# Another order of ScalarE's and VectorE's stages in a tile pipeline, and a projection with 41 rows padded to 128

## The chip, the core and the metric

The kernel runs on one core of one Trainium2 chip. The metric is device time in microseconds (us), the median of several runs. TensorE has two clock levels, 1.2 and 2.4 GHz; the profile's "granted clock" is 0.50 at the lower one and 1.00 at the upper one, and a mean in between over a stretch that holds both.

## What is computed

64 audio clips of 25 frames give 1600 tokens of 192 features. Cut to what matters here:

```python
h = tok(x)                       # DFT power, mel, log, then one linear map to 192
h = h + attn0(layernorm(h))      # ternary attention, 12 heads of 16
h = h + ffn0(layernorm(h))       # rmsnorm, 8-bit rounding, 192 -> 2 x 512,
                                 #   y = silu(gate) * up, rmsnorm, rounding, 512 -> 192
h = h + attn1(layernorm(h))      # softmax attention, 12 heads of 64; each head's output is
                                 #   weighted by a log probability from mean and variance over heads
h = h + moe(layernorm(h))        # rmsnorm, router, top-1 of 16 experts, 192 -> 768 -> 192
```

## The kernel before, in words

It is written engine by engine: each engine has its own in-order program, and semaphores tie them together. The 1600 tokens are 13 tiles of 125 rows (5 clips), the last of 100. There are four stages.

1. Head. Loads by SP; the spectrum (`spectrum`, L410), squares on ScalarE (L758), mel sums (`mel`, L417), logarithm (L763) into `logmel`, 41 rows: 40 mel bands and a row of ones for the bias. `w_all` (41 x 768) holds the fused weights: the embedding itself (L972) and the first q, k, v projection (L777). Then the first projection, L451: for each tile two matmuls with 41 rows of contraction, `logmel` as the weights (41 x 125) and half of `w_all` (41 x 384) streaming; ScalarE copies the results out (L782 to L785, recorded under the helper L751).
2. First attention (L456 to L513, `ternary`, `mask0`, `thresholds`, `add_attn0`).
3. The main pipeline: the FFN, the second attention, its norm and the router for all tiles. `pipeline(eng, stages, tiles)` runs steps s = 0 to 17 on every engine; in step s each listed stage works on tile s minus its lag, in the order of the list. The engine's order is that list and nothing else. A stage first waits for its inputs' semaphores, and an engine that waits lets nothing behind it pass.
4. Routing, and the experts over 28 slots of 128 tokens (`slot_pipeline`).

The stages of step s that the change and the prediction touch:

- TensorE (L667), in this order: `x2_turn`, `ffn_in` (L562, tile s-1), `qk1` (L532, s-2), `normed_turn` (L601, s-5), `probs_turn` (L572, s-3), `router_mm` (L618, s-5), `yq_turn` (L626, s-1), `scores1` (L635 and L644, s-2), `gated_turn` (L551, s-4), `ffn_out` (L663), `pv1` (L591, s-3), `project1` (L581, s-4), `v1` (L610, s-2), `xq_turn` (L542).
- ScalarE (L925): `gate_sigmoid` (L857, 858, 860, 861) makes the sigmoid of the gate in three steps and the scaled `up` factor; `dev_square` (L900) squares what POOL's `deviation` left; `log_var` (L828); `y_square` (L865) sums y squared; `qkT1_copy` (three copies, L751) empties the banks of `qk1`, which `probs_turn` then writes; `scale_row` (L885 and a copy) makes the normed row that `normed_turn` reads; `nT_copy` feeds `router_mm`.
- VectorE (L1282): `variance` (L1225, L1228; tile s-4), `silu` (L1151, 1154, 1156, 1157, 1160; tile s-1), `quantise_y` (L1169 to L1175; tile s-1), which ends in `yq`, the input of `yq_turn`; `gate_heads` (L1234 to L1240), and so on.
- POOL (L1408), unchanged: `scale_squares` (L1405; needs `variance`; tile s-4), then `powers("y")` (L1370; needs the end of `silu`; tile s-1), which `quantise_y` waits for, then three more reciprocal roots, `deviation` (L1399), `residual`, `add_bias`.

```python
pipeline(g, [(scale_squares, 4), (powers("y", 28), 1), (powers("quant", 26), 0),
             (powers("x2", 30), 1), (deviation, 3), (powers("h3", 32, 2), 4),
             (residual, 4), (add_bias, 1)], NT)
```

ScalarE's function tables are loaded by themselves ahead of L758 and L763, and by hand at L924.

Of the kernel before, what the change touches and what calls it, by code (L numbers as in the profile page):

```python
# [44 lines left out]
AUG = MELS + 1  # L45
WAVE = 400
WAVES = TOKENS // WAVE
ALL0 = 4 * DIM
# [62 lines left out]
def pipeline(eng, stages, tiles):  # L111


    top = max(lag for _, lag in stages)

    def step(s):
        for stage, lag in stages:
            if not isinstance(s, int) or 0 <= s - lag < tiles:
                stage(s - lag)

    for s in range(top + 1):
        step(s)
    with eng.Fori(top + 1, tiles) as s:
        step(s)
    for s in range(tiles, tiles + top):
        step(s)


def tile_of(t3, t):

    if isinstance(t, int):
        return t3[:, t, :]
    return t3[:, bass.ds(t, 1), :].rearrange("p a n -> p (a n)")


def build(nc, frames, consts, melT, dct, w_proj, w_qkv0, w_in, g_in, w_out0, g_out,
          w_qkv1, w_out1, b_out, ln_w, w_router, experts, out, rows_dram):
    ctx = ExitStack()
    with ctx:
# [5 lines left out]
        def sem(name):  # L145
            if name not in sems:
                sems[name] = ctx.enter_context(nc.semaphore(name))
            return sems[name]

        bank = [ctx.enter_context(nc.psum_tensor("bank0", [128, 512], F32))]  # L150
# [9 lines left out]
        def C(name, rows=128):  # L160
            a, b = CONST[name]
            return cst[0:rows, a:b]
# [27 lines left out]
        def carve(start):  # L190
            at = [start]

            def take(n, dt=F32, rows=128):
                words = n if dt is not BF16 else -(-n // 2)
                a = big[0:rows, at[0]:at[0] + words]
                at[0] += words
                assert at[0] <= 8 * PAIR
                return a if dt is F32 else a.bitcast(dt)[:, 0:n]
            return take, at

        EARLY = 6 * PAIR
        take, early_end = carve(0)
# [5 lines left out]
        melT_sb = take(MELS, rows=2 * BINS)  # L208
        dct_sb = take(AUG, rows=MFCC + 1)
        wproj_sb = take(DIM, rows=MFCC + 1)  # L210
        w_all = take(ALL0, rows=AUG)
        w_cent = take(DIM, rows=AUG)
        w_centT = take(2 * AUG, rows=KC).rearrange("p (c n) -> p c n", c=2)
        wq0 = take(2 * 3 * DIM, rows=KC).rearrange("p (c n) -> p c n", c=2)
        frame = take(TOKENS, rows=FRAME)
        power = take(TOKENS, rows=2 * BINS)
        logmel = take(NT * ROWS, rows=AUG)
        assert early_end[0] <= EARLY, early_end[0]

        take, _ = carve(EARLY)  # L220
# [13 lines left out]
        take, _ = carve(EARLY)  # L234
# [88 lines left out]
        def chain(eng, name, t=0, steps=0, first=0, own=None):  # L323


            n = [first]
            chains.append((name, n, first + own if own else steps))

            def link(ins):
                n[0] += 1  # L330
                ins.then_inc(sem(name), 1)
                eng.wait_ge(sem(name), t * steps + n[0] if steps else n[0])
            return link
# [13 lines left out]
        W_MEAN = scal[:, 28:29]  # L347
# [395 lines left out]
        def _(act):  # L743
# [6 lines left out]
            def copy(out_, in_):  # L750
                return act.activation(out_, in_, ACT.Copy)  # L751

            act.wait_ge(sem("in_const"), 16)
            act.wait_ge(sem("logmel_ones"), 1)

            def square(w):
# [17 lines left out]

            for half in range(2):
                act.wait_ge(sem("w_fused_mm"), half + 1)
                copy(w_all[:, DIM + half * 288:DIM + (half + 1) * 288], bank[5 + half][0:AUG, 0:288])\  # L777
                    .then_inc(sem("w_all"), 1)

            for t in range(NT):  # L780
# [133 lines left out]
            def softmax_exp(t):  # L914
                at_least(act, sem("probs_turned"), 3 * t)
                act.wait_ge(sem("rowmax"), t + 1)
                for n in range(HEADS):
# [4 lines left out]


            act.preload_act_table_set("natural_log_exp_and_others")  # L924
            pipeline(act, [(x2T_copy, 2), (dev_square, 4), (gate_sigmoid, 1), (log_var, 4),  # L925
                          (y_square, 1), (qkT1_copy, 2), (scale_row, 5), (nT_copy, 5),
                          (probsT_copy, 3), (yqT_copy, 1), (outT_copy, 4), (router_exp, 5),
                          (softmax_exp, 2), (vx_copy, 2), (xqT_copy, 0)], NT)

# [29 lines left out]
        def _(v):  # L959

            v.wait_ge(sem("in_const"), 16)
            for dst, src in ((ident16, "ident"), (tri16, "tri"), (ones16, "ones")):
# [6 lines left out]
                .then_inc(sem("colsum"), 1)  # L969
            link = chain(v, "w_step")  # L970
            v.wait_ge(sem("emb_mm"), 1)
            link(v.tensor_copy(w_all[:, 0:DIM], bank[7][0:AUG, 0:DIM]))  # L972
            link(v.tensor_reduce(W_MEAN[0:AUG, :], w_all[:, 0:DIM], AX.X, ALU.add))
            link(v.tensor_scalar(W_MEAN[0:AUG, :], W_MEAN[0:AUG, :], 1.0 / DIM, None, ALU.mult))
            v.tensor_scalar(w_cent, w_all[:, 0:DIM], W_MEAN[0:AUG, :], None, ALU.subtract)\
                .then_inc(sem("w_cent"), 1)
            v.sem_inc(sem("w_all"), 1)
            v.wait_ge(sem("wsum_mm"), 1)
# [294 lines left out]
            def router_prob(t):  # L1273
# [5 lines left out]

            v.memset(row[:, :], 0.0).then_inc(sem("vx_ones"), 1)  # L1280
            v.wait_ge(sem("vx_ones"), 2)
            pipeline(v, [(variance, 4), (silu, 1), (quantise_y, 1), (gate_heads, 4),  # L1282
                          (router_max, 5), (quantise, 0), (hidden_scales, 0),
                          (router_prob, 5), (row_max, 2), (product, 3), (add_ffn_norm, 1),
                          (mean_heads, 3), (add_attn1_norm, 4)], NT)
# [78 lines left out]
        @block.gpsimd  # L1364
        def _(g):
            def powers(name, a, n=1):

                def stage(t):
                    g.wait_ge(sem(name + "_var"), t + 1)
                    g.tensor_tensor(small[0:ROWS, a + n:a + 2 * n], small[0:ROWS, a:a + n],  # L1370
                                    C("minus_half", ROWS)[:, 0:n], ALU.pow)\
                        .then_inc(sem(name + "_rsqrt"), 1)
                return stage

            g.memset(logmel, 1.0).then_inc(sem("logmel_ones"), 1)
            g.wait_ge(sem("in_const"), 16)
            g.wait_ge(sem("var0"), 1)
            g.tensor_tensor(rstd0[:, :], var0[:, :],
                            C("minus_half", ROWS)[:, 0:1].to_broadcast([ROWS, NT]), ALU.pow)\
                .then_inc(sem("rstd0"), 1)  # L1380


            prod3 = prod.rearrange("p (h d) -> p h d", h=HEADS)
            dev3 = dev.rearrange("p (h d) -> p h d", h=HEADS)

            def add_bias(t):

                g.wait_ge(sem("x2"), t + 1)
                g.tensor_tensor(tile_of(h, t), tile_of(h, t), boutb[:, :], ALU.add)\
                    .then_inc(sem("h2_biased"), 1)  # L1390

            def residual(t):
                g.wait_ge(sem("x3"), t + 1)
                g.tensor_tensor(h3, tile_of(h, t), h3, ALU.add).then_inc(sem("residual"), 1)

            def deviation(t):

                g.wait_ge(sem("mean"), t + 1)
                g.tensor_tensor(dev3, prod3, mean64[:, :].unsqueeze(1).to_broadcast([ROWS, HEADS, D1]),  # L1399
                                ALU.subtract).then_inc(sem("dev"), 1)  # L1400

            def scale_squares(t):

                g.wait_ge(sem("ivar"), t + 1)
                g.tensor_tensor(dev3, dev3, ivar64[:, :].unsqueeze(1).to_broadcast([ROWS, HEADS, D1]),  # L1405
                                ALU.mult).then_inc(sem("scaled"), 1)
# [6 lines that stand above are left out]
            g.wait_ge(sem("onehot"), 2)  # L1413
            for p in range(4):
                g.memset(slot_rows[p], 0.0).then_inc(sem("rows_zero"), 1)
            g.wait_ge(sem("rows_zero"), 4)
            g.wait_ge(sem("slots"), 1)
            g.wait_ge(sem("row_stored"), 16 * NT)

            def gather(s):  # L1420
                if s >= 4:
                    g.wait_ge(sem("y_slots"), s - 3)
                g.indirect_dma_start(slot_rows[s % 4], None, rows_dram,  # L1423
                                     bass.IndirectOffsetOnAxis(ap=slot_i[:, s:s + 1], axis=0),
                                     bounds_check=TOKENS - 1, oob_is_err=False)\
                    .then_inc(sem(f"rows_in{s % 4}"), 16)

            for s in range(4):
                gather(s)
            for s in range(NS):  # L1430
                if s + 4 < NS:
                    gather(s + 4)
                g.wait_ge(sem("y_slots"), s + 1)
                g.indirect_dma_start(out_rows, bass.IndirectOffsetOnAxis(ap=slot_i[:, s:s + 1], axis=0),
                                     y_out[s % 2], None,
                                     bounds_check=TOKENS - 1, oob_is_err=False)\
                    .then_inc(sem(f"y_stored{s % 2}"), 16)
            for p in range(2):
                g.wait_ge(sem(f"y_stored{p}"), 8 * NS)
# [56 lines left out]
```

## Time and profile before

| | |
|---|---|
| runs, median (lowest to highest) | 733.3 us (730.04 to 734.96) |
| the profiled execution, its own time | 740.41 us |
| its span, first to last instruction | 738.5 us |
| mean granted clock over the span | 0.79 |
| PE, DVE, ACT, POOL busy | 551.7, 418.9, 309.8, 156.5 us |
| first projection, L451 | 24.8 to 54.3 us |
| main pipeline | about 165 to 576 us |

Two views show what bounds a stretch. The busy table by stretches gives each engine's busy time and the granted clock. The timeline of one engine gives for each group of instructions its start, its length (of the whole group), its shape and count, and in brackets how long the engine sat idle before it and which instruction ended that.

### The profile page before, as it was taken

To read this page: it belongs to the slowest core of one execution; us is meant where nothing else is said; L and a number is where in the kernel's file an instruction comes from. 1 tells how busy PE (TensorE), PEld (TensorE's weight loads), DVE (VectorE), ACT (ScalarE), POOL (GpSimd) and SP (SyncE) were. 2 spreads that over 40 slices of the span, in tenths; PEclk is the share of its full clock that TensorE was granted. 3 is DMA by queue.
4 is the path that set the end of the run, shared out by engine and by line. 5 is a ranking of instruction groups with operands and counts; after the bars stand their busy time and mean duration, and the time that the engine had idled before them with its cause. 6 is when DMAs were issued, how large, how long until landed. Compare 5 with 4: busy or idle time off the path is not lost.

```text
span 738.5 us, 11746 instructions
## 1 busy us (share of the span) xinstructions
PE 551.7 (75%) x3642; PEld 463.9 (63%) x3643; DVE 418.9 (57%) x985; ACT 309.8 (42%) x691; POOL 156.5 (21%) x170
## 2 busy tenths in 40 slices
PE   5992433542998979878779779779874269999995
PEld 1441223541866968767767767767864159999995
DVE  3347997985346674777777777775544621111110
ACT  2442566002364452554554554564431034444440
POOL 0001000001012030331331231231122124444442
PEclk9755555555586785999999999999976569999998
DMA  8300000019600000000000000000000442200000
GB/s 219 96 2 0 0 0 0 0 47 431 290 1 1 0 1 14 1 13 12 0 12 12 0 12 12 1 13 13 13 12 13 160 159 73 71 28 3 0 0 0
DMA packets 8007, 32.05 MB, mean 43 GB/s; under 512 B 2748, under 2 KB 5362, under 8 KB 6767
## 3 DMA queue, kind: packets, MB, share of 16 engines
q1 hardware_dynamic: 4846, 27.62, 10.7%
q0 software_dynamic: 3136, 4.13, 2.0%
q8 instruction: 13, 0.21, 0.1%
q14 instruction: 12, 0.09, 0.0%
HBM read 31.14 MB, written 5.68 MB: 50 GB/s over the span
## 4 chain that ended last, share of the span: by engine, by line
PE 46%; DVE 21%; issue 17%; POOL 7%; ACT 5%; DMA 2%; DVEq 1%; ACTq 0%; POOLq 0%; SPq 0%
PE bank L734 8%; PE bank L718 5%; PE bank L451 4%; PE bank L532 4%; PE bank L723 3%; POOL small L1370 3%; PE bank L591 3%; PE bank L508 3%; PE bank L644 3%; PE bank L610 3%; ACT big L751 2%; DVE var L1225 2%; POOL heads_mem L1399 2%; PE bank L581 2%; POOL heads_mem L1405 2%
## 5 line engine op out<-in xcount | busy, mean ns | idle before, releaser
L751 ACT ACTIVATE big<-bank 96x250 f32<-96x250 f32 (+8 forms) x223 | 106.3, 516 | 200.5 <-PE bank L551 47.3
L1370 POOL TENSOR_TENSOR small<-small,cst 125x1 f32<-125x1 f32 (+1 forms) x52 | 32.0, 615 | 346.4 <-DVE small L1126 167.2
L532 PEld LDWEIGHTS bank<-big,w_mem 96*128 96x128 f32 x624 | 81.6, 214 | 2.9 <-ACT big L751 1.3
L532 PE MATMUL bank<-big,w_mem 96*128 96x125 f32 x624 | 81.7, 297 | 1.0 <-ACT big L751 1.0
L1357 DVE SCALAR_TENSOR_TENSOR w_mem<-bank,w_mem 128x192 f32<-128x192 f32 x28 | 11.7, 418 | 105.0 <-PE bank L734 105.0
L734 PE MATMUL bank<-big,w_mem 128*128 x336 | 61.8, 334 | 0.0
L918 ACT ACTIVATE big<-bank,nmax 125x125 f32<-125x125 f32 x156 | 41.4, 397 | 36.4 <-DVE nmax L1199 36.4
L734 PEld LDWEIGHTS bank<-big,w_mem 128*128 128x128 f32 x336 | 53.9, 190 | 3.3
L951 ACT ACTIVATE w_mem<-bank 128x384 f32<-128x384 f32 x56 | 24.4, 488 | 73.1 <-PE bank L723 72.9
L591 PE MATMUL bank<-big 125*125 125x65 f32 x312 | 41.1, 294 | 8.8 <-ACT big L751 8.8
L591 PEld LDWEIGHTS bank<-big 125*125 125x125 f32 x312 | 39.6, 209 | 10.9 <-issue 10.9
L1423 POOL DMA_INDIRECT w_mem<-rows_dram,slot_i x28 | 28.8, 1030 | 75.5 <-DVE w_mem L1357 63.4
L718 PE MATMUL bank<-w_mem,h_mem 128*128 128x128 f32 x336 | 43.7, 281 | 0.0
L610 PE MATMUL bank<-w_mem,big 96*125 96x384 f32 x104 | 41.7, 549 | 1.3 <-DVE heads_mem L1210 1.3
L718 PEld LDWEIGHTS bank<-w_mem,h_mem 128*128 128x128 f32 x336 | 41.0, 197 | 0.4 <-issue 0.2
L751 ACT ACTIVATE h_mem<-big 128x1152 f32 x28 | 32.6, 1164 | 19.1 <-issue 18.7
L644 PEld LDWEIGHTS bank<-big 64*125 64x125 f32 x312 | 34.8, 206 | 6.9 <-PE bank L635 6.9
L601 PE MATMUL bank<-cst,row 125*96 125x125 f32 x26 | 7.4, 379 | 42.1 <-ACT row L885 42.1
L508 PE MATMUL bank<-big 125*125 (+1 forms) x156 | 23.4, 268 | 20.3 <-DVE h_mem L1102 16.6
L644 PE MATMUL bank<-big 64*125 64x125 f32 x312 | 37.5, 300 | 0.7
L581 PE MATMUL bank<-wo,big 128*125 128x192 f32 x156 | 35.0, 384 | 0.9 <-ACT big L751 0.9
L508 PEld LDWEIGHTS bank<-big 125*125 125x125 bf16 x156 | 21.1, 183 | 22.6 <-issue 18.8
(247 smaller groups left out, 1061.1 us busy)
## 6 DMA issues: line engine op xcount, KB each, us to landing
big<-in_experts SPq DMA_DIRECT2D x8, 2304.0 KB, 16.9
rows_dram<-row SPq DMA_DIRECT2D x13, 219.7 KB
w_mem<-in_w_qkv SPq DMA_DIRECT2D x1, 1728.0 KB, 16.2
big<-in_w_in SPq DMA_DIRECT2D x1, 768.0 KB, 8.2
big<-in_frames SPq DMA_DIRECT2D x4, 156.2 KB
cst<-in_consts SPq DMA_DIRECT2D x1, 597.5 KB, 5.5
wo<-in_w_out SPq DMA_DIRECT2D x1, 576.0 KB, 16.6
w_mem<-rows_dram,slot_i POOLq DMA_INDIRECT x28, 2.1
```

The costliest lines, as they stand in the source:

```text
L451: pe.matmul(bank[4 * (t % 2) + half][0:ROWS, 0:2 * DIM], logmel[:, t * ROWS:(t + 1) * ROWS], w_all[:, half * 2 * DIM:(half + 1) * 2 * DIM] ...
L508: mm = pe.matmul(o, signs[half][:, n * ROWS:(n + 1) * ROWS], v[:, head * D0:(head + 1) * D0], start=True, stop=True)
L532: mm = pe.matmul(bank[5 + j // 4][:, (j % 4) * ROWS:(j % 4 + 1) * ROWS], w1[:, c, j * 128:(j + 1) * 128], x2T[:, c, :], start=(c == 0), st ...
L581: mm = pe.matmul(bank[2][0:ROWS, 0:DIM], outT[:, c * ROWS:(c + 1) * ROWS], wo1[:, c, :], start=(c == 0), stop=(c == 5))
L591: mm = pe.matmul(bank[3 + head // 6][0:ROWS, (head % 6) * 65:(head % 6 + 1) * 65], probsT[:, n * ROWS:(n + 1) * ROWS], vx[:, head, :], sta ...
L610: mm = pe.matmul(bank[3 + half][0:ROWS, 0:384], x2T[:, c, :], w1[:, c, 2 * INNER + half * 384:2 * INNER + (half + 1) * 384], start=(c == 0 ...
L644: return pe.matmul(bank[5 + n // 4][0:ROWS, (n % 4) * ROWS:(n % 4 + 1) * ROWS], qkT1[p:p + 64, j * ROWS:(j + 1) * ROWS], qkT1[p:p + 64, (6 ...
L718: pe.matmul(h_at(f), held[p % 2][:, f * 128:(f + 1) * 128], xT[:, 0:SLOTS], start=(f < 2), stop=False)
L734: mm = pe.matmul(bank[5 + p % 2][:, 0:DIM], hidT[p % 2][:, at * SLOTS:(at + 1) * SLOTS], big[:, bass.ds(own + (FF + REST + f * DIM), DIM)] ...
L751: return act.activation(out_, in_, ACT.Copy)
L918: ins = act.activation(probs[:, n * ROWS:(n + 1) * ROWS], bank[5 + n // 4][0:ROWS, (n % 4) * ROWS:(n % 4 + 1) * ROWS], ACT.Exp, bias=nmax[ ...
L1370: g.tensor_tensor(small[0:ROWS, a + n:a + 2 * n], small[0:ROWS, a:a + n], C("minus_half", ROWS)[:, 0:n], ALU.pow)\
```

## The change

On ScalarE `gate_sigmoid` and `scale_row` come first, `dev_square` and `log_var` later; on VectorE `silu` comes ahead of `variance`. `w_all` and `logmel` get 128 rows, the added ones of `w_all` zero and those of `logmel` one, so the products are the same; a memset on POOL makes the zeros, and two waits see to its being done. A table set is loaded by hand at the start of ScalarE's program.

```diff
-        w_all = take(ALL0, rows=AUG)
+        w_all = take(ALL0)
-        logmel = take(NT * ROWS, rows=AUG)
+        logmel = take(NT * ROWS)
...
+            act.preload_act_table_set("natural_log")
             act.wait_ge(sem("in_const"), 16)
+            act.wait_ge(sem("w_all_zero"), 1)
             act.wait_ge(sem("logmel_ones"), 1)
...
-            pipeline(act, [(x2T_copy, 2), (dev_square, 4), (gate_sigmoid, 1), (log_var, 4),
-                          (y_square, 1), (qkT1_copy, 2), (scale_row, 5), (nT_copy, 5),
+            pipeline(act, [(x2T_copy, 2), (gate_sigmoid, 1), (scale_row, 5), (dev_square, 4),
+                          (y_square, 1), (qkT1_copy, 2), (nT_copy, 5), (log_var, 4),
                           (probsT_copy, 3), (yqT_copy, 1), (outT_copy, 4), (router_exp, 5),
                           (softmax_exp, 2), (vx_copy, 2), (xqT_copy, 0)], NT)
...
+            v.wait_ge(sem("w_all_zero"), 1)
+            link(v.tensor_copy(w_all[0:AUG, 0:DIM], bank[7][0:AUG, 0:DIM]))
...
-            pipeline(v, [(variance, 4), (silu, 1), (quantise_y, 1), (gate_heads, 4),
+            pipeline(v, [(silu, 1), (variance, 4), (quantise_y, 1), (gate_heads, 4),
...
+            g.memset(w_all, 0.0).then_inc(sem("w_all_zero"), 1)
             g.memset(logmel, 1.0).then_inc(sem("logmel_ones"), 1)
```

The other lines of the diff write `w_all[0:AUG, ...]` where `w_all[:, ...]` stood.

## Rows read from the trace of the kernel before

**Rows 1.** The page's second part: granted clock in 40 slices of 18.5 us.

```profile
PEclk9755555555586785999999999999976569999998
```

**Rows 2.** Busy time by stretches, first projection: engines, then granted clock, DMA share, GB/s.

```profile
24.80:29.30 4.50, 4.45 (x14) 2.64 (x15) 2.31 (x7) 2.85 (x9) 0.00 (x0) 0.99 0.26 99
29.30:54.30 25.00, 24.95 (x40) 12.41 (x38) 12.03 (x31) 10.21 (x30) 0.00 (x0) 0.50 0.01 1
```

**Rows 3.** Timeline of the head: start, length, instruction, idle time before it.

```profile
0.74 1.45 POOL L1375 MEMSET big<- 41x1625 f32 x1 [0.29 <-POOLq L1450]
...
11.37 1.28 ACT L758 ACT_TABLE_LOAD   x1 [11.22 <-PE bank L410]
...
13.32 1.53 PE L417 MATMUL bank<-big 102*40 102x400 f32 x2 [0.41 <-ACT big L758]
```

**Rows 4.** Waits summed from 261 to 514 us: total, times, longest.

```profile
PE bank L601 <- ACT row L885: 28.2, 9, 3.4
```

**Rows 5.** Timeline of PE, one tile of the main pipeline.

```profile
377.80 1.07 PE L562 MATMUL bank<-win,big 96*125 96x512 bf16 x4 [0.97 <-ACT big L751]
...
387.55 0.64 PE L601 MATMUL bank<-cst,row 125*96 125x125 f32 x2 [3.32 <-ACT row L885]
...
391.11 0.38 PE L626 MATMUL bank<-ident,big 125*128 125x125 bf16 x4
...
405.26 1.07 PE L562 MATMUL bank<-win,big 96*125 96x512 bf16 x4 [0.97 <-ACT big L751]
```

**Rows 6.** Timeline of ACT, the same tile.

```profile
379.15 0.84 ACT L900 ACTIVATE heads_mem<-heads_mem 125x768 f32<-125x768 f32 x1 [1.21 <-POOL heads_mem L1399]
...
381.93 0.63 ACT L861 ACTIVATE big<-big 125x512 f32<-125x512 f32 x1
...
385.00 0.63 ACT L865 ACTIVATE big<-big 125x512 f32<-125x512 f32 x1 [2.20 <-DVE big L1154]
...
385.63 1.52 ACT L751 ACTIVATE big<-bank 128x500 f32<-128x500 f32 x3
387.04 0.46 ACT L885 ACTIVATE row<-row,small 125x192 f32<-125x192 f32 x1
```

**Rows 7.** Timeline of DVE, the same tile.

```profile
380.44 1.51 DVE L1225 TENSOR_REDUCE var<-heads_mem 125x64 f32<-125x768 f32 x1
...
383.12 1.86 DVE L1154 TENSOR_TENSOR big<-big 125x512 f32<-125x512 f32 x1
...
387.22 0.21 DVE L1169 TENSOR_SCALAR small<-small 125x1 f32<-125x1 f32 x1 [0.74 <-POOL small L1370]
...
388.44 0.43 DVE L1174 TENSOR_SCALAR big<-big 125x512 bf16<-125x512 f32 x1
```

**Rows 8.** Timeline of POOL, the same tile.

```profile
382.62 1.81 POOL L1405 TENSOR_TENSOR heads_mem<-heads_mem,ivar 125x768 f32<-125x768 f32 x1 [0.76 <-DVE ivar L1228]
386.56 0.55 POOL L1370 TENSOR_TENSOR small<-small,cst 125x1 f32<-125x1 f32 x1 [2.14 <-DVE small L1160]
```

**Rows 9.** Busy time by stretches around three pauses of PE; columns as in rows 2.

```profile
271.75:295.25 23.50, 22.36 (x97) 20.48 (x98) 12.58 (x36) 7.95 (x24) 1.45 (x3) 0.50 0.04 11
...
305.30:306.90 1.60, 0.03 (x1) 0.04 (x1) 0.82 (x4) 1.57 (x5) 0.55 (x1) 1.00 0.00 0
306.90:313.00 6.10, 6.04 (x55) 5.39 (x56) 5.33 (x17) 2.60 (x6) 0.66 (x1) 1.00 0.01 3
384.25:387.50 3.25, 0.00 (x0) 0.00 (x0) 2.41 (x6) 2.49 (x6) 0.72 (x2) 1.00 0.00 0
387.75:391.00 3.25, 3.25 (x17) 3.25 (x17) 3.08 (x7) 1.85 (x5) 0.00 (x0) 0.50 0.00 0
```

**Rows 10.** Timeline of PE, an earlier tile, with the clock at 0.50 for long.

```profile
262.63 1.08 PE L562 MATMUL bank<-win,big 96*125 96x512 bf16 x4 [0.90 <-ACT big L751]
...
276.11 0.58 PE L626 MATMUL bank<-ident,big 125*128 125x125 bf16 x4
...
298.86 1.07 PE L562 MATMUL bank<-win,big 96*125 96x512 bf16 x4 [0.97 <-ACT big L751]
```

More of the change, by code:

```diff
@@ L776, in _ @@
                 act.wait_ge(sem("w_fused_mm"), half + 1)
-                copy(w_all[:, DIM + half * 288:DIM + (half + 1) * 288], bank[5 + half][0:AUG, 0:288])\
+                copy(w_all[0:AUG, DIM + half * 288:DIM + (half + 1) * 288], bank[5 + half][0:AUG, 0:288])\
                     .then_inc(sem("w_all"), 1)
@@ L971, in _ @@
             v.wait_ge(sem("emb_mm"), 1)
-            link(v.tensor_copy(w_all[:, 0:DIM], bank[7][0:AUG, 0:DIM]))
-            link(v.tensor_reduce(W_MEAN[0:AUG, :], w_all[:, 0:DIM], AX.X, ALU.add))
+            v.wait_ge(sem("w_all_zero"), 1)
+            link(v.tensor_copy(w_all[0:AUG, 0:DIM], bank[7][0:AUG, 0:DIM]))
+            link(v.tensor_reduce(W_MEAN[0:AUG, :], w_all[0:AUG, 0:DIM], AX.X, ALU.add))
             link(v.tensor_scalar(W_MEAN[0:AUG, :], W_MEAN[0:AUG, :], 1.0 / DIM, None, ALU.mult))
-            v.tensor_scalar(w_cent, w_all[:, 0:DIM], W_MEAN[0:AUG, :], None, ALU.subtract)\
+            v.tensor_scalar(w_cent, w_all[0:AUG, 0:DIM], W_MEAN[0:AUG, :], None, ALU.subtract)\
                 .then_inc(sem("w_cent"), 1)
```

## The prediction

> **What bounds the kernel now.** I read the granted clock first. The page's slices show TensorE at the lower level from slice 2 to slice 10 and dips later [rows 1]. The busy table of the first projection shows why slice 2 is low: PE works 4.45 of 4.5 us at 0.99, and then 24.95 of 25.0 us at 0.50 [rows 2]. It never pauses, and yet the clock fell; what it did before the fall were L451's matmuls with 41 of 128 rows. So 25 us of the path run at 1.2 GHz. In the head before it, PE waits 0.41 us for a square that stands behind a table load [rows 3].
>
> In the main pipeline the sum of waits comes next: PE waited for L885 (`scale_row`) 9 times in 9 tiles, 28.2 us in all [rows 4]. The timelines of one tile show the period: `ffn_in` ends at 378.87, and one period later at 406.33, so 27.46 us a tile [rows 5]. I call the end of `ffn_in` F. PE ends `qk1` at F+5.4 and stands until F+8.7, because ScalarE comes to `scale_row` only behind `y_square` and the three copies [rows 6], and `y_square` waits for VectorE's y. That y is late because `variance` stands ahead of `silu` and because L1154 took 1.86 us: it began at 383.12 and ended 0.55 us after POOL's L1405, which ran from 382.62 to 384.43 beside it [rows 7, 8]. The pause also costs clock: 1.00 in the pause, 0.50 for the 3.25 us after it [rows 9]. Seven tiles show this; one earlier tile fell at a like pause and stayed at 0.50 for 23.5 us [rows 9], and took 36.2 us from F to F [rows 10].
>
> **The change, part by part.** The sum is made against the profiled execution's 740.4 us (span 738.5 and 1.9 around it). The median of the runs shown, 733.3, is 7.1 below that, about what the one long tile holds over the others (8.8). In the sum that tile has a term of its own, so nothing is taken off for it again.
>
> *Padding.* The fast part of L451 takes 4.45/14 = 0.318 us a record, the slow part 24.95/38 (52 records less 14; 40 are listed as two are cut by the edge) = 0.657 [rows 2]. If the clock stays up with 128 rows, 38 x 0.339 = 12.9 us go. Nothing else is late then: ScalarE's copies and VectorE's statistics kept up in the fast stretch, with 2.85 and 2.31 us busy of 4.5. The bounds are 0 and 12.9. I take 12.9, since every stretch at 1.00 that PE fills after it has matmuls of 64 rows or more, and only the 41-row one fell while full. The new memset is 768 columns against 1625 in 1.45 us, so 0.7 us (estimate), done by about 3 us; its first reader comes after the table load at 11.37 [rows 3]. Without that cover it would cost 0.7.
>
> The Trainium skill (TensorE: Matmul & The Clock Gate, "🎯 Why this matters for your kernels") says that a TensorE kept busy without gaps keeps its full clock. By it L451's fall would have nothing to do with its rows and the padding would give 0; the trace does not agree, since the engine had no gap when it fell. That result is a rival below.
>
> *Table load by hand.* Two loads go from the head to the idle start. Only the first is on the path, for the 0.41 us that PE waits. Between 0 and 0.41 I take 0.4 [rows 3].
>
> *The two orders.* No DMA is moved, and no wait of SP changes. I go through one tile from F.
> - ScalarE. The sigmoid starts at F instead of behind `dev_square`, whose end is F+1.1. From there it takes 2.6 (379.99 to 382.56), so it ends at F+2.7; `scale_row` 0.46 and its copy, taken as half of that, end at F+3.5; `dev_square` 0.84: F+4.3; `y_square` with its sum 0.73 (385.00 to 385.73): F+5.1; the three copies 1.5: F+6.6; `nT_copy`, taken as 0.4: F+7.0 [rows 6].
> - VectorE. `silu` now meets the sigmoid: L1154 from F+2.8. POOL's L1405 no longer runs beside it, so I take 0.7 instead of 1.86 (bounds: the 0.55 that it needed once POOL was done, and 1.86): F+3.5. The rest of `silu` ends 1.4 later, but its last step waits for `y_square`: F+5.3. Only then `variance`: 2.2 from its start to POOL's start (380.44 to 382.62), so `scale_squares` runs from F+7.5 to F+9.3 [rows 7, 8].
> - POOL. Here is the new wait. POOL's list has `scale_squares` ahead of `powers("y")`. Before, `scale_squares` was long done when y's variance came, and `powers("y")` started at 386.56, that is F+7.7. Now y's variance is there at F+5.3, but POOL waits for `ivar` and works on it until F+9.3. `powers("y")` follows to F+9.9, and `quantise_y` starts at F+10.0 (F+8.35 before) and gives `yq` 1.65 later, at F+11.7 instead of F+10.0 [rows 7, 8]. Behind the waiting `quantise_y` stand `gate_heads` and all else on VectorE.
> - TensorE. `normed_turn` goes at F+5.4, `probs_turn` follows the copies to F+7.2, `router_mm` follows `nT_copy` to F+7.7. Then comes `yq_turn`. Before, PE reached it at F+12.2 and found `yq` ready [rows 5]; now it arrives at F+7.7 and waits until F+11.7. The old pause of 3.3 us is gone, and one of 4.0 us stands in its place. Behind it wait `scores1`, `gated_turn`, `pv1`, `project1`, `v1`, and so the next F.
>
> What does that pause cost? The start of the second half is 0.5 us earlier (F+11.7 against F+12.2). From `yq_turn` to the next F it is 15.2 us with the clock up (391.11 to 406.33) [rows 5] and 23.8 in the tile that had lost it (276.11 to 299.93) [rows 10]. So a tile takes 26.9 us or 35.5, against 27.5. Which one holds turns on whether the clock falls in the pause, and on how fast it comes back. All pauses of 3.3 us and more in the pipeline were followed by a fall; one of 1.6 us was not [rows 9]. After the old pause came the turns L601 and L572, in which the clock rose again after some 3.3 us (seven tiles). The new pause comes after these. What follows it is `yq_turn`, `scores1`, `gated_turn` and `pv1`, and in the one tile that ran them at 0.50 the clock rose only with `project1`/`v1`, at 295 [rows 9, 10]. I take 35.5, nearest to that row.
>
> Steps 4 to 13 have both `scale_squares` and `yq_turn`. In step 4 the clock is low already from the fill and the pause is covered by a slow `qk1` (nothing changed); step 5 is the long tile, 36.2 to 35.5; steps 6 to 13 gain 8.0 each, 64. The drain (no `silu`) has `scale_row` a little earlier: 1 us off, between 0 and 4.
>
> Sum: 740.4 - 12.9 - 0.4 + 64 - 0.7 - 1 = 789.4, so 789 us. If two or three tiles escape or the slow ones take 1 us more or less, it is 765 to 805.
>
> **The rivals.**
> 1. The clock stays up (the other side: faster). Its place is the pause ahead of `yq_turn`, its price 8.6 us a tile, and it decides at a pause nearer to the 1.6 us that kept the clock than to 3.3. For it: the walk above adds a dozen small terms, and each tile has one pause as before. Against: the order on POOL makes the 4.0. A tile is then 26.9: steps 6 to 13 give -0.6 each, -4.8; step 5 gives -9.3; 740.4 - 12.9 - 0.4 - 4.8 - 9.3 - 1 = 712.0.
> 2. The clock falls but is back as soon as today. For it: seven of eight falls in the steady tiles were short. Against: what ended them now lies ahead of the pause. 3.25 us at half clock cost 1.6: a tile takes 28.5, +1.0 in eight steps and -7.7 in step 5: 740.4 - 13.3 + 8.0 - 7.7 - 1 = 726.4, so 0.9% under the median.
> 3. Padding doesn't keep the clock, as zeros add no work or rows are not what counted, with the forecast otherwise: 789 + 13 = 802.
>
> **How the numbers follow.** Forecast 0.50, rival 1 0.26, rival 2 0.17, rival 3 0.07. The time is the forecast's, 789. The range from 710 to 803 takes in rivals 1 and 2 with the forecast; about 0.15 is left out, of rival 3 and the ends. The forecast's own range is 765 to 805. A measurement of this kernel tells about 1% from no change (runs lie within 0.4% of their median), here 726 to 741. Faster: rival 1 and a third of rival 2, 0.31. Same: the rest of rival 2, 0.11. Slower: forecast and rival 3, with what lies between, 0.58.
>
> **What would show it.** Right: L451 in about 17 us at 1.00; PE's L626 waits some 4 us for L1174 in ten steps, and L601 hardly at all for L885; POOL's L1370 behind `silu` starts right at the end of L1405; L1154 near 0.7 us; from F to F 35 us, with 0.50 through L644 and L591. Wrong: if L451 falls to 0.50 again, the padding's term; if L626 waits under 2 us, the walk over POOL; if it waits 4 us and L644 still takes 2.55 us, the clock's term, and the time is rival 1's or 2's.

## The result and the profile after

| | before | after |
|---|---|---|
| median of the runs on one chip, us | 734.13 (730.04 to 735.52, 4 runs) | 788.59 (786.32 to 792.15, 4 runs) |
| ratio after to before | | 1.0756 [1.0695, 1.0818] |
| profiled execution, us | 740.4 | 787.6 |
| its span, us; mean granted clock | 738.5; 0.79 | 785.5; 0.752 |

The changed kernel is 7.6% slower. Ratios, here and below, are against runs of the kernel before on the same chip. Some executions of a kernel run 1 to 2% longer than the rest at a lower granted clock; the ratios leave these out, and the profiled execution of the kernel before is one of them, so that the two spans differ by 47.0 us and the medians by 54.5.

Its code lines sit two to four lower than before (L885 is L887, L1154 is L1157, L1174 is L1177, L1370 is L1373, L1405 is L1409); TensorE's lines up to L663 are the same.

The granted clock of the page after, in slices of 19.6 us, stands against [rows 1]:

```profile
PEclk9965555555987685968768596775975559999999
```

Slices 0 and 1 are up now, and the middle of the row is lower. Stretches after, by busy time of PE, PEld, DVE, ACT, POOL, then granted clock, DMA share, GB/s. The first is the first projection (against [rows 2]), the others lie around one pause of a main step (against [rows 9]):

```profile
23.50:40.75 17.25, 17.07 (x52) 9.64 (x52) 12.68 (x35) 12.99 (x40) 0.00 (x0) 1.00 0.10 38
361.25:365.00 3.75, 0.03 (x1) 0.03 (x2) 1.60 (x6) 0.75 (x2) 1.91 (x2) 1.00 0.00 0
365.50:382.25 16.75, 16.30 (x72) 15.00 (x71) 9.19 (x28) 4.81 (x17) 1.16 (x2) 0.50 0.04 13
382.75:391.50 8.75, 7.78 (x53) 6.12 (x52) 5.04 (x12) 5.04 (x11) 3.60 (x4) 1.00 0.00 0
```

L451 is done in 17.07 us with the clock up. In the main pipeline TensorE stands still for 4 us, and what it does next it does for 16.75 us at 1.2 GHz. Waits summed from 260 to 520 us (against [rows 4]):

```profile
POOL heads_mem L1409 <- DVE ivar L1231: 46.2, 8, 6.4
...
PE bank L626 <- DVE big L1177: 32.0, 8, 4.0
...
DVE small L1172 <- POOL small L1373: 20.0, 8, 2.5
```

L601's wait for `scale_row` is gone from the list; L626 (`yq_turn`) has taken its place with 4.0 us each time. TensorE's timeline of one step after (against [rows 5, 10]):

```profile
352.68 1.07 PE L562 MATMUL bank<-win,big 96*125 96x512 bf16 x4 [0.97 <-ACT big L751]
...
360.46 0.51 PE L618 MATMUL bank<-router,big 96*125 96x16 f32 x4
364.97 0.39 PE L626 MATMUL bank<-ident,big 125*128 125x125 bf16 x4 [4.00 <-DVE big L1177]
...
366.53 4.72 PE L644 MATMUL bank<-big 64*125 64x125 f32 x24
...
373.73 5.28 PE L591 MATMUL bank<-big 125*125 125x65 f32 x24 [0.40 <-ACT big L751]
378.80 3.98 PE L581 MATMUL bank<-wo,big 128*125 128x192 f32 x12
382.62 2.75 PE L610 MATMUL bank<-w_mem,big 96*125 96x384 f32 x8
...
386.66 1.07 PE L562 MATMUL bank<-win,big 96*125 96x512 bf16 x4 [0.97 <-ACT big L751]
```

F, the end of `ffn_in`, is at 353.75 and 387.73: 33.98 us a step. L644 takes 4.72 us where it takes 2.55 with the clock up, L591 5.28 for 2.80. At the end of L581 the clock comes back, and L610 runs at full speed. The other engines in the same step (against [rows 7, 8]):

```profile
356.58 0.69 DVE L1157 TENSOR_TENSOR big<-big 125x512 f32<-125x512 f32 x1 [0.66 <-ACT big L863]
...
358.70 1.48 DVE L1228 TENSOR_REDUCE var<-heads_mem 125x64 f32<-125x768 f32 x1
...
360.85 1.80 POOL L1409 TENSOR_TENSOR heads_mem<-heads_mem,ivar 125x768 f32<-125x768 f32 x1 [5.76 <-DVE ivar L1231]
362.61 0.55 POOL L1373 TENSOR_TENSOR small<-small,cst 125x1 f32<-125x1 f32 x1
363.27 0.21 DVE L1172 TENSOR_SCALAR small<-small 125x1 f32<-125x1 f32 x1 [2.50 <-POOL small L1373]
...
364.49 0.43 DVE L1177 TENSOR_SCALAR big<-big 125x512 bf16<-125x512 f32 x1
```

y's variance is there by 358.8, but POOL is bound to do L1409 (`scale_squares`) ahead of it and waits for `ivar` until 360.8. `powers("y")` (L1373) starts right behind L1409, and `yq` is ready at 364.92, F+11.2.

Where the 47.0 us between the two spans come from, by TensorE's timelines of both (a step goes from its F to the next one; the steps before are those of one execution):

| stretch | change, us | predicted |
|---|---|---|
| to the end of L451 | -13.6 (L451 -12.3, head -1.3) | -13.3 |
| from there to F of step 4 | -4.4 | 0 |
| step 4 | +6.1 (27.4 to 33.5) | 0 |
| step 5 | -2.3 (36.2 to 33.9) | -0.7 |
| steps 6 to 12 | +49.5 (26.9 to 33.98 each) | +56 |
| step 13 | +7.1 (26.4 to 33.55) | +8 |
| drain | +1.6 | -1 |
| routing and experts (from L677) | +3.0 | 0 |

### The profile page after: what moved, and what is told of

Same layout as the page of the kernel before. It is cut to its first block, busy times and chain, and to the rows that moved or that the text cites. A ratio compares the mean times of both kernels' runs of the same rounds, so it can differ in the third digit from the quotient of the medians.

```text
span 785.5 us, 11755 instructions
## 1 busy us (share of the span) xinstructions
PE 585.2 (74%) x3642; PEld 503.4 (64%) x3643; DVE 408.6 (52%) x985; ACT 303.9 (39%) x690; POOL 156.5 (20%) x171
## 4 chain that ended last, share of the span: by engine, by line
PE 38%; issue 25%; DVE 19%; POOL 9%; ACT 4%; DMA 3%; DVEq 1%; POOLq 0%; ACTq 0%; SPq 0%
PE bank L734 7%; PE bank L718 5%; PE bank L591 3%; POOL small L1373 3%; PE bank L644 3%; PE bank L723 3%; POOL heads_mem L1409 3%; PE bank L508 3%; POOL heads_mem L1403 2%; PE bank L532 2%; PE bank L451 2%; DMA w_mem<-rows_dram,slot_i 2%; DVE mean L1221 2%; PE bank L610 2%; PE bank L581 1%
## 5 line engine op out<-in xcount | busy, mean ns | idle before, releaser
L751 ACT ACTIVATE big<-bank 96x250 f32<-96x250 f32 (+8 forms) x223 | 102.9, 513 | 277.9 <-PE bank L551 81.2
L1373 POOL TENSOR_TENSOR small<-small,cst 125x1 f32<-125x1 f32 (+1 forms) x52 | 31.9, 614 | 353.6 <-DVE small L1129 165.3
L532 PEld LDWEIGHTS bank<-big,w_mem 96*128 96x128 f32 x624 | 76.6, 203 | 2.7 <-ACT big L751 1.3
L532 PE MATMUL bank<-big,w_mem 96*128 96x125 f32 x624 | 76.8, 286 | 1.0 <-ACT big L751 1.0
L591 PE MATMUL bank<-big 125*125 125x65 f32 x312 | 63.6, 395 | 6.1 <-ACT big L751 6.1
L591 PEld LDWEIGHTS bank<-big 125*125 125x125 f32 x312 | 61.7, 308 | 9.3 <-issue 9.3
L1360 DVE SCALAR_TENSOR_TENSOR w_mem<-bank,w_mem 128x192 f32<-128x192 f32 x28 | 11.7, 418 | 105.1 <-PE bank L734 105.1
L644 PEld LDWEIGHTS bank<-big 64*125 64x125 f32 x312 | 53.5, 303 | 9.5 <-PE bank L635 9.5
L644 PE MATMUL bank<-big 64*125 64x125 f32 x312 | 57.0, 403 | 0.7
L920 ACT ACTIVATE big<-bank,nmax 125x125 f32<-125x125 f32 x156 | 41.4, 399 | 35.9 <-DVE nmax L1202 35.9
L581 PE MATMUL bank<-wo,big 128*125 128x192 f32 x156 | 48.8, 496 | 0.9 <-ACT big L751 0.9
L581 PEld LDWEIGHTS bank<-wo,big 128*125 128x125 f32 x156 | 45.1, 311 | 1.3 <-ACT big L751 1.3
L626 PE MATMUL bank<-ident,big 125*128 125x125 bf16 x52 | 6.3, 258 | 48.7 <-DVE big L1177 48.7
L751 ACT ACTIVATE h_mem<-big 128x1152 f32 x28 | 32.6, 1164 | 19.1 <-issue 18.7
L610 PE MATMUL bank<-w_mem,big 96*125 96x384 f32 x104 | 38.9, 519 | 1.3 <-DVE heads_mem L1213 1.3
```

What stands on the lines that cost most here:

```text
L532: mm = pe.matmul(bank[5 + j // 4][:, (j % 4) * ROWS:(j % 4 + 1) * ROWS], w1[:, c, j * 128:(j + 1) * 128], x2T[:, c, :], start=(c == 0), st ...
L581: mm = pe.matmul(bank[2][0:ROWS, 0:DIM], outT[:, c * ROWS:(c + 1) * ROWS], wo1[:, c, :], start=(c == 0), stop=(c == 5))
L591: mm = pe.matmul(bank[3 + head // 6][0:ROWS, (head % 6) * 65:(head % 6 + 1) * 65], probsT[:, n * ROWS:(n + 1) * ROWS], vx[:, head, :], sta ...
L610: mm = pe.matmul(bank[3 + half][0:ROWS, 0:384], x2T[:, c, :], w1[:, c, 2 * INNER + half * 384:2 * INNER + (half + 1) * 384], start=(c == 0 ...
L644: return pe.matmul(bank[5 + n // 4][0:ROWS, (n % 4) * ROWS:(n % 4 + 1) * ROWS], qkT1[p:p + 64, j * ROWS:(j + 1) * ROWS], qkT1[p:p + 64, (6 ...
L920: ins = act.activation(probs[:, n * ROWS:(n + 1) * ROWS], bank[5 + n // 4][0:ROWS, (n % 4) * ROWS:(n % 4 + 1) * ROWS], ACT.Exp, bias=nmax[ ...
```

## The experiments

The theory under test: the padding saves its 13 us by holding the clock in L451; the two orders cost some 60 us, as POOL's list makes `yq` late, TensorE stands 4.0 us ahead of `yq_turn`, and the clock falls there and stays down for half a step. The rival of most weight: the clock is a bystander, and a step is long since its chain of waits is longer.

**The two halves apart.** `pad_only` is the changed kernel with both orders put back; `orders_only` is the kernel before with the two new orders.

```
-pipeline(act, [(x2T_copy, 2), (gate_sigmoid, 1), (scale_row, 5), (dev_square, 4),
-               (y_square, 1), (qkT1_copy, 2), (nT_copy, 5), (log_var, 4),
+pipeline(act, [(x2T_copy, 2), (dev_square, 4), (gate_sigmoid, 1), (log_var, 4),
+               (y_square, 1), (qkT1_copy, 2), (scale_row, 5), (nT_copy, 5),
...
-pipeline(v, [(silu, 1), (variance, 4), (quantise_y, 1), (gate_heads, 4),
+pipeline(v, [(variance, 4), (silu, 1), (quantise_y, 1), (gate_heads, 4),
```

> The changed kernel with both stage orders put back; the 128 rows and the table load by hand stay. My theory (41 rows let the clock fall, 128 hold it, whatever the added rows hold): L451 takes 17 us at 1.00 instead of 29.4, the head about 1 us less, the pipeline as in the kernel before, 27.4 us a tile: 718 to 723 us. Rival (a TensorE that never stops holds its clock, so rows are not the cause; or zeros add nothing): L451 falls to 0.50 again, 732 to 735 us.

> The kernel before with the two new stage orders and nothing else. My theory (the orders alone cost some 69 us): L451 29 us at 0.50, TensorE waits 4.0 us for yq in every full tile, 34 us from one end of ffn_in to the next, 798 to 805 us. Rival (the slow tiles come of where the pipeline happens to start, 14 us earlier in the changed kernel): tiles of 27 to 29 us, 735 to 750 us.

`pad_only` took 717.08 us (715.83 to 728.97, 4 runs), ratio 0.9786 [0.9754, 0.9819]; `orders_only` 800.08 us (798.86 to 801.3, 2 runs), ratio 1.0936 [1.0893, 1.0979]. L451's two stretches in `orders_only`, columns as above:

```profile
24.80:29.30 4.50, 4.21 (x13) 2.49 (x14) 2.07 (x5) 2.87 (x9) 0.00 (x0) 1.00 0.26 100
29.30:53.00 23.70, 23.70 (x39) 12.14 (x38) 11.59 (x31) 10.04 (x29) 0.00 (x0) 0.51 0.01 2
```

L451 in `pad_only`:

```profile
24.00:42.00 18.00, 17.07 (x52) 9.63 (x52) 13.01 (x36) 13.71 (x40) 0.00 (x0) 1.00 0.09 34
```

With 41 rows L451 falls again, with the orders old or new; with 128 it holds, with the orders new or old. Padding gains 2.1%, 1 us better than the theory's range; the orders lose 9.4%, as expected.

**How many rows?** `pad64` is the kernel before with both operands at 64 rows, set by the changed kernel's memset and with its two waits; the orders and the table loads are the old ones.

```
-        w_all = take(ALL0, rows=AUG)
+        w_all = take(ALL0, rows=64)
...
-        logmel = take(NT * ROWS, rows=AUG)
+        logmel = take(NT * ROWS, rows=64)
```

> The kernel before with both operands of the first projection at 64 rows (41 and 23 of zeros) in place of 41; nothing else is changed. If the clock follows the number of rows in use, 64 rows lie between the 41 that ran at 0.50 of the clock and the 128 that ran at 1.00. Theory: 64 is still low: the projection falls back to 0.50 and takes 29 us, 730 to 735 us as before. Rival: 64 rows hold the clock as 128 did, 17 us at 1.00, 715 to 721 us. In between (a fall some way through it): 722 to 729 us.

Its two runs took 716.4 and 728.8 us, too far apart for a total, but the stage decides. L451 in its profile:

```profile
25.25:42.50 17.25, 17.06 (x52) 9.47 (x52) 12.99 (x36) 13.09 (x40) 0.00 (x0) 1.00 0.06 24
```

17.06 us at 1.00: the rival holds, and my theory that 64 rows would be too few fell. 64 rows do all that 128 do here, and as neither the orders nor the table loads were changed, it is the rows that hold the clock.

**POOL's order.** `pool_swap` is the changed kernel with `powers("y")` ahead of `scale_squares`.

```
-pipeline(g, [(scale_squares, 4), (powers("y", 28), 1), (powers("quant", 26), 0),
+pipeline(g, [(powers("y", 28), 1), (scale_squares, 4), (powers("quant", 26), 0),
```

> The changed kernel with one more swap: on POOL the root for y stands ahead of the scaling of the squares. My theory (yq is late because POOL's list holds the root behind a stage that waits for variance): yq comes at F+9.1 instead of F+11.7, TensorE's pause shrinks from 4.0 to about 1.4 us, like the one of 1.6 us that kept the clock; the clock stays at 1.00 and a tile takes 24.7 to 26.5 us: 695 to 715 us. Rival 1 (the clock falls with any pause at that place): pause 1.4 us but 0.50 through L644 and L591, tile 31 to 33 us, 765 to 785 us. Rival 2 (yq is late for another reason): nothing changes, 788 us.

767.67 us (767.10 to 769.95, 4 runs), ratio 1.0491 [1.0463, 1.0518]: the size that I gave was missed by 50 us, and the first rival's time and step came, at a longer pause than it named. All engines of one step:

```profile
387.34 1.80 POOL L1409 TENSOR_TENSOR heads_mem<-heads_mem,ivar 125x768 f32<-125x768 f32 x1 [1.45 <-DVE ivar L1231]
...
387.78 1.65 DVE L1175 TENSOR_SCALAR big<-big,small 125x512 f32<-125x512 f32 x1
389.46 0.43 DVE L1177 TENSOR_SCALAR big<-big 125x512 bf16<-125x512 f32 x1
...
389.95 0.39 PE L626 MATMUL bank<-ident,big 125*128 125x125 bf16 x4 [2.49 <-DVE big L1177]
```

The pause shrank from 4.00 to 2.49 us and not to 1.4, since L1409 now runs beside L1175, which takes 1.65 us for its usual 0.49. And 2.49 us was enough: the clock fell in all steps and was back after 13.5 or 17 us; a step took 30.9 to 32.6 us. So POOL's order makes 1.5 us of the pause of 4.0, but a shorter pause in this place costs nearly as much.

**The pause filled.** `fill_pause` and `fill_all` put 30 and 48 matmuls on other data ahead of the wait for `yq`. They add work; the computation is complete.

```
             def yq_turn(t):
+                for _ in range(48):
+                    pe.matmul(bank[2][:, 256:256 + DIM], wout16[:, 0, 0:128], wout16[:, 1, :],
+                              start=True, stop=True)
                 pe.wait_ge(sem("yq"), t + 1)
```

> The changed kernel with 30 matmuls of 128 rows and 192 columns, whose result nobody reads, ahead of TensorE's wait for yq; the computed values stay the same. They take about 3.7 us and should fill the pause and add nothing else. My theory (of the 7 us a tile nearly all is the clock that the pause loses, hardly any the wait itself): yq comes no sooner, but the clock stays at 1.00 and a tile takes 27 us: 715 to 725 us. Rival (the wait itself costs, by all that is queued behind it): a tile stays at 34 us, 785 to 792 us.

> The changed kernel with 48 matmuls on other data (128x192, bf16, results not read) ahead of the wait for yq in place of the 30 that left 1.5 us of it; they add work and leave nothing out. Theory (the fall of the clock is what costs, and the 1.5 us that stayed idle is why some steps still fell with 30): the pause of 4.0 us is full, no step falls, each takes 26.4 to 27 us: 710 to 722 us. Rival (the falls that were left with 30 have another cause, such as the mix of the matmuls behind): some steps still take 32 us, 735 to 745 us. Second rival (the dummy matmuls themselves lengthen the path, as TensorE comes late to yq_turn): all steps alike, 28 us or more, 725 us or more with the clock up.

With 30: 740.71 us (740.47 to 740.94, 2 runs), ratio 1.0125 [1.0091, 1.0159], above the range of the theory and far from the rival's. They took 2.63 us, and 1.5 us of pause was left, after which some steps fell and others did not. Five rows of TensorE's timeline, `yq_turn` and the `ffn_in` behind it:

```profile
339.74 1.07 PE L562 MATMUL bank<-win,big 96*125 96x512 bf16 x4 [0.97 <-ACT big L754]
352.05 0.39 PE L629 MATMUL bank<-ident,big 125*128 125x125 bf16 x4 [1.53 <-DVE big L1180]
372.19 1.07 PE L562 MATMUL bank<-win,big 96*125 96x512 bf16 x4 [0.97 <-ACT big L754]
384.50 0.39 PE L629 MATMUL bank<-ident,big 125*128 125x125 bf16 x4 [1.52 <-DVE big L1180]
398.66 1.07 PE L562 MATMUL bank<-win,big 96*125 96x512 bf16 x4 [0.97 <-ACT big L754]
```

Two steps with the same pause took 32.45 us (the clock fell at 354.0) and 26.47 us (it did not). With 48: 723.22 us (722.87 to 723.56, 2 runs), ratio 0.9891 [0.9834, 0.9947], 1.2 us above the theory's range. Its main pipeline as one stretch, and a step of TensorE's timeline:

```profile
260.00:517.00 257.00, 237.44 (x1974) 211.34 (x1973) 184.32 (x466) 136.56 (x377) 68.40 (x75) 1.00 0.03 9
```

```profile
467.41 1.08 PE L562 MATMUL bank<-win,big 96*125 96x512 bf16 x4 [0.90 <-ACT big L754]
...
475.56 4.12 PE L624 MATMUL bank<-wout 128*128 128x192 bf16 x48
479.80 0.39 PE L629 MATMUL bank<-ident,big 125*128 125x125 bf16 x4
...
480.89 2.55 PE L647 MATMUL bank<-big 64*125 64x125 f32 x24
```

257 us without a fall, at 26.4 to 26.8 us a step. `yq` is as late as in the changed kernel, TensorE does 4.1 us of useless work in each step, and the kernel is 65 us faster than the changed one (788.59 - 723.22). This settles it: with `yq` just as late and the clock up, a step is no longer than the 27.4 us of the kernel before, and the clock that falls at the pause costs the 65. The wait is still paid at its length. From the start of `yq_turn` to the next F it is 15.2 us where the clock stays up (in `fill_all`, in all but one step of `pad_only`, and in the steps of `row_early` below that held it) and 22.8 after the change; so a later `yq_turn` makes the step longer by as much.

**Other work in the pause.** `pe_swap` puts `scores1` ahead of `yq_turn` on TensorE's list of the changed kernel.

```
...
-                          (probs_turn, 3), (router_mm, 5), (yq_turn, 1), (scores1, 2),
+                          (probs_turn, 3), (router_mm, 5), (scores1, 2), (yq_turn, 1),
...
```

> The changed kernel with one edit on TensorE's list: scores1 stands ahead of yq_turn, so its matmuls run where TensorE waited 4.0 us for yq. Theory (the step is long because TensorE pauses ahead of yq_turn and the clock comes back only 17 us later): a wait of 0 to 1 us is left ahead of yq_turn, the clock stays at its upper level through scores1 and pv1 or comes back within 6 us, a step takes 26 to 28 us in place of 34.0: 710 to 730 us. Rival 1 (the pause only moves, because the later yq makes gated_turn or ffn_out wait as long, and the clock falls there): a new wait of 2.5 us or more behind scores1, a step of 31 to 34 us: 765 to 790 us. Rival 2 (the new order is slow for another reason than the pause): about 785 us with no wait over 1 us on TensorE.

743.24 us (742.37 to 745.37, 4 runs), ratio 1.0167 [1.0113, 1.022]: between the theory and rival 1, both missed. From 260 to 520 us TensorE waited:

```profile
PE bank L551 <- DVE heads_mem L1243: 17.4, 9, 1.9
```

The pause ahead of `yq_turn` is gone. One of 1.9 us ahead of `gated_turn` (L551) has come, as `gate_heads` stands behind the late `quantise_y` on VectorE. The clock fell within 2.5 us behind it in each step and was back after 6.75 or 10 us; a step took 28.5 to 30.2 us.

**ScalarE's order alone.** `act_alone` keeps ScalarE's new order and the padding, with VectorE's old order (the diff is that of `pad_only` for VectorE alone).

> The changed kernel with VectorE's old order (variance ahead of silu); ScalarE keeps the new one. Theory: log_var behind y_square and nT_copy no longer holds the gates back on VectorE, but qk1's copies wait on ScalarE for y_square, so a pause of 4 to 6 us stands ahead of probs_turn in place of 4.0 us ahead of yq_turn; the clock falls there, the turns that follow it bring it back as they do today within about 4 us, a step takes 28 to 30 us: 725 to 745 us. Rival (what decides is that there is a pause of over 2 us at all, wherever it stands): the clock stays down for 15 us or more, 31 to 35 us a step: 765 to 795 us.

768.74 us (768.54 to 768.93, 2 runs), ratio 1.0513 [1.0454, 1.0572]. TensorE's waits from 260 to 520 us:

```profile
PE bank L572 <- ACT big L751: 39.1, 9, 4.4
```

The pause of 4.3 us ahead of `probs_turn` is as expected; the time lies with the rival, though not as it said. Steps of some 35.8 and 29.1 us took turns: after one pause the clock stayed at 0.50 for 20.5 us, after the next for 6.75. So my rule that the turns bring it back soon, which seven steps of the kernel before had shown, holds for half of the steps here. VectorE's new order alone wasn't tried: `log_var`, ahead of `y_square` on ScalarE's old list, would wait for a variance that stands behind `silu`, and `silu` waits for `y_square`.

**A smaller pause, and none.** `row_early` is padding with three stages of ScalarE's old list in the opposite order; `row_scores` adds `pe_swap`'s edit.

```
...
-                          (y_square, 1), (qkT1_copy, 2), (scale_row, 5), (nT_copy, 5),
+                          (scale_row, 5), (qkT1_copy, 2), (y_square, 1), (nT_copy, 5),
...
```

> Padding, VectorE's old order, and on ScalarE's list scale_row and qkT1_copy moved ahead of y_square, where their inputs are ready; against padding alone (717 us, a pause of 3.3 us ahead of normed_turn in each step of about 27.2 us, after which the clock is back 3.3 us later) the pause ahead of normed_turn should go. Theory (a pause of 2 us or more that stands right ahead of yq_turn and scores1 brings the clock down for long): TensorE now comes to yq_turn about 7.9 us after the end of ffn_in, yq is there 10.0 us after it as in padding alone, so a new pause of 2.0 to 2.5 us stands ahead of yq_turn, the clock falls in it and stays low through scores1 and pv1, a step takes 29 to 33 us: 735 to 775 us, slower than padding alone though its pause is a third shorter. Rival (the shorter pause is what counts): 25 to 26 us a step, 695 to 712 us.

> As row_early, and scores1 ahead of yq_turn on TensorE's list. Theory: scores1 fills TensorE from 7.9 to 11.2 us after the end of ffn_in, yq (10.0 us) is there by then, gate_heads (12.4 us) makes gated_turn wait 0.8 us, under the waits that have brought the clock down; the clock stays up in the full steps, a step takes TensorE's own 22.3 us with the short waits of today, 23 to 24.5 us: 675 to 700 us, faster than both kernels. Rival 1 (VectorE's chain sets the step then: quantise_y and gate_heads come late against a shorter step): a wait of 1.5 to 3 us ahead of gated_turn, the clock falls in some steps as with scores1 moved in the changed kernel, 27 to 30 us: 715 to 745 us.

`row_early` took 748.35 us (746.09 to 750.61, 2 runs), ratio 1.0216 [1.009, 1.0341]: slower than padding alone, as the theory had it. Rows of TensorE's timeline:

```profile
314.15 1.07 PE L562 MATMUL bank<-win,big 96*125 96x512 bf16 x4 [0.97 <-ACT big L751]
324.44 0.39 PE L626 MATMUL bank<-ident,big 125*128 125x125 bf16 x4 [1.70 <-DVE big L1177]
338.60 1.07 PE L562 MATMUL bank<-win,big 96*125 96x512 bf16 x4 [0.97 <-ACT big L751]
...
369.84 1.07 PE L562 MATMUL bank<-win,big 96*125 96x512 bf16 x4 [0.97 <-ACT big L751]
380.13 0.39 PE L626 MATMUL bank<-ident,big 125*128 125x125 bf16 x4 [1.70 <-DVE big L1177]
...
400.26 1.07 PE L562 MATMUL bank<-win,big 96*125 96x512 bf16 x4 [0.97 <-ACT big L751]
```

The same pause of 1.70 us, in the same place: 24.45 us a step where the clock held, 30.42 where it fell (at 381.75, for 13.5 us). The pause is 1.6 us shorter than that of `pad_only`, but stands ahead of work through which the clock came back late.

`row_scores` took 704.12 us (701.56 to 713.63, 5 runs), ratio 0.961 [0.9531, 0.9688]: the fastest kernel of the study, 1.8% under padding alone by the two ratios, though 4 us above the theory's range. TensorE's timeline in the profile, of the run of 713.6 us:

```profile
376.93 2.85 PE L610 MATMUL bank<-w_mem,big 96*125 96x384 f32 x8 [0.50 <-DVE heads_mem L1213]
...
381.07 1.07 PE L562 MATMUL bank<-win,big 96*125 96x512 bf16 x4 [0.97 <-ACT big L751]
...
389.75 0.61 PE L618 MATMUL bank<-router,big 96*125 96x16 f32 x4 [0.42 <-ACT big L751]
...
394.99 0.86 PE L551 MATMUL bank<-cst,heads_mem 125*128 125x125 f32 x6 [0.46 <-DVE heads_mem L1243]
...
406.34 1.07 PE L562 MATMUL bank<-win,big 96*125 96x512 bf16 x4 [0.97 <-ACT big L751]
```

Full steps take 23.9 to 25.3 us where the clock held, three of them 25.3 and not 23 to 24.5, and 29.8 and 30.1 in the two where it fell: no pause over 1 us is left, but the 22.3 us that I took for TensorE's own did not count the new waits of 0.4 to 0.5 us for ScalarE and VectorE.

**The old pause filled.** `pad_fill` is padding with both old orders and 38 such matmuls ahead of `normed_turn`, behind a wait for `h3_centred`, which was long there.

> Padding with both old orders, and 38 matmuls on other data (128x192, bf16, 3.3 us, results not read) ahead of the wait for normed; they add work and leave nothing out. Theory: the pause of 3.3 us is full, so the clock does not fall in the full steps; the 3.3 us at half clock that followed each pause gave a loss of 1.6 us, so a step takes 25.3 to 25.8 us in place of 27.2: 698 to 706 us. Rival (the fall in this place costs nothing, as the waits behind it take it up): 714 to 720 us.

Two runs took 705.1 and 719.3 us, which settles no total; in the profile (the run of 719.3) full steps took 25.4 to 26.2 us where the clock held, against the theory's 25.3 to 25.8 and 27.3 with padding alone, and 27.0 to 27.5 in the three where it fell all the same.

## Why the prediction was right, and where it was not

The time (789.0 against 788.6) came out closer than its steps did; errors in them cancelled, which is luck. Against the spans the sum is 2.0 us off (49.0 for 47.0).

- **What bounds the kernel before**: right. `pad_only` takes away L451's fall and gains 2.1%; the clock, not the number of matmuls, is what both halves of the change act on.
- **Padding**: 12.9 forecast, 12.3 measured in L451 with 17.07 us at 1.00. That rival 3 (zero rows don't hold the clock) fails is shown by `pad_only` against `orders_only`. The Trainium skill (TensorE: Matmul & The Clock Gate, "🎯 Why this matters for your kernels") has a TensorE without gaps keep its clock; L451 with 41 rows was busy for 23.70 of 23.70 us at 0.51 in `orders_only`, so the trace does not agree.
- **The walk through the engines**: right in its order and nearly in its sizes. `yq` at F+11.2 (forecast 11.7), TensorE at `yq_turn` at F+7.2 (7.7), pause 4.00 (4.0), L1157 0.69 us (0.7), L1373 right behind L1409. The cause that it named, POOL's list, makes 1.5 us of the 4.0, as `pool_swap` shows; of the 2.5 that stay there, 1.2 come with the slower L1175.
- **What the pause costs**: that the clock falls and is back late is right, and `fill_all` shows it as the cause; rivals 1 and 2 fail on the falls, eight out of eight between 260 and 520 us. The size was off: 35.5 us a step from the one long step of before, 33.98 measured. `yq` came 0.5 us sooner, and from `yq_turn` to the next F it took 22.8 us and not 23.8, as the clock was back 17.5 us after `yq_turn` began, at the end of `project1`, and not after 19.4. Steps 6 to 13 took 271.4 us for the 284 forecast, but before the change they had taken 214.8 and not the 220 of the sum, so they cost 56.6 and not 64.
- **Step 4, "nothing changed"**: wrong by 6.1 us. The prediction had the clock low from the fill there. In the profile before it had been up again from 210.5 to 226.75 us and fell beside a wait of 1.3 us ahead of `v1` (L610) in step 3, and the slow `qk1` (L532) that followed covered the pause. After, the same wait brought no fall, and the pause was 4.48 us long. Rows of TensorE's timeline, two of before and two of after:

```profile
227.64 5.48 PE L610 MATMUL bank<-w_mem,big 96*125 96x384 f32 x8 [1.32 <-DVE heads_mem L1210]
...
236.10 10.44 PE L532 MATMUL bank<-big,w_mem 96*128 96x125 f32 x48
```

```profile
213.19 2.85 PE L610 MATMUL bank<-w_mem,big 96*125 96x384 f32 x8 [1.32 <-DVE heads_mem L1213]
...
229.55 0.60 PE L626 MATMUL bank<-ident,big 125*128 125x125 bf16 x4 [4.48 <-DVE big L1177]
```

  So step 4 took 33.5 us. `orders_only`, with 41 rows, has the same 4.48 us and 33.9 us a step, so the padding is not the reason. The missing fall is also 3.5 of the 4.4 us by which the stretch ahead of step 4 is shorter, for which the sum had no term.
- **Drain and tail**: forecast -1, measured +4.6. The drain is longer in `orders_only` too, by 2.1 us. From L677 on the thirteen profiles take 158.0 to 161.1 us, `orders_only` with the same lists 158.8, so the 3.0 us there are no more than executions differ by.
- **Table load**: 0.4 forecast; the head is 1.3 shorter. L417's wait for the load is gone. But L451 starts at 23.6 to 25.2 us in the ten profiles with this head and at 24.9 and 25.1 in the two with the old one, so a gain of 1.3 is not shown.

The two terms that were too large or missing (64 for 56.6, 0 for 6.1) are nearly equal and opposite, and so are the misses of the early steps and step 5 (-4.4 and -1.6) and that of drain and tail (+5.6).

A pause's length doesn't tell its price, as the runs together show; pauses and steps are of steps 5 to 12 of the main pipeline:

| kernel | pause, us, ahead of | clock at 0.50 after it, us | step, us |
|---|---|---|---|
| `fill_all` | none over 1 | no fall | 26.4 to 26.8 |
| `row_early` | 1.7 to 2.3, `yq_turn` | none, 13.5 or 17 | 24.5 or 30.4 to 33.2 |
| `fill_pause` | 1.5 to 1.9, `yq_turn` | none, 13.5 or 17 | 26.5, or 32.5 to 34.4 |
| `pe_swap` | 1.9, `gated_turn` | 6.75 or 10 | 28.5 to 30.2 |
| `pool_swap` | 2.5, `yq_turn` | 13.5 or 17 | 30.9 to 32.6 |
| `pad_only` | 3.3 to 3.7, `normed_turn` | 3.3 | 27.2 to 27.7 |
| after | 4.0, `yq_turn` | 17 | 34.0 |
| `act_alone` | 4.3, `probs_turn` | 6.75 or 20.5 | 29.1 to 29.4 or 35.7 to 35.9 |

The length alone does not decide: 3.3 us ahead of the turns cost less than 1.7 us ahead of `scores1` when the clock fell there. Nor does the place alone: a pause ahead of `normed_turn` that was followed by 3.3 us at 0.50 in seven tiles was followed by 23.5 in one [rows 9]. Why the same 1.53 us brought the clock down in one step and not in the next stays open.

## What to carry to other kernels

Price a wait on TensorE by the clock it may cost and by the matmuls that stand behind it, and not by its own length alone: here a step with a pause of 4.0 us took 7.5 us more than one in which useless matmuls filled it, 65 us over the kernel. When a producer is moved ahead on one engine's list, walk the lists of all the others, POOL's too, for an operation that now makes its consumer wait. A stage that is full and yet runs at 0.50 may be cured by more rows in its operands, zeros included.

## What the runs showed of the hardware

- L451 with 41 rows fell to 0.50 while TensorE was busy throughout; with 64 rows (23 of zeros in one operand) and with 128 it stayed at 1.00 for all its 17.1 us.
- Pauses of 1.5 and 1.7 us were followed by a fall in some steps, though the kernel before kept its clock through one of 1.6 us [rows 9] and `fill_pause` through one of 2.0 us in step 4. The wait of 1.3 us ahead of `v1` in step 3 was followed by some 20.5 us at 0.50 in three of the thirteen profiles, by 3.5 in five and by no fall in five.
- `row_scores` and `pad_fill` show falls in a few full steps (at 288 and 417.8 us, and at 348, 426.5 and 453.8 us) without any wait over 1 us ahead of them; the profiles are of the runs of 713.6 and 719.3 us. What brings them down is open.
- VectorE's L1175 took 1.65 us beside POOL's L1409 and 0.49 alone, and L1157 0.69 alone where [rows 7, 8] show 1.86 (there L1154) beside the same POOL operation. The Trainium skill (SBUF — State Buffer, "Who interferes with whom") says that VectorE, in a mode that uses two ports or with two inputs in SBUF, shares a pair of ports with POOL as an exclusive lock, so that the later one waits until the first has finished; the trace agrees in the main: L1175 ended 0.29 us after L1409 (389.43 and 389.14), where a full wait and its own 0.49 us would have made 389.63.
